# Per-step answers of a recurrent cell leave PSUM in two full copies per half tile, and DMA moves their four diagonal blocks, instead of four copies of 32 rows

## The edit

The questions write their 16 columns into the bank with the block index s outermost, so that the columns of two blocks lie together. ScalarE moves each half in two copies of 128 rows by 256 elements into a new SBUF tile `ANS`. SyncE then starts four DMA transfers, each of 32 rows, from the diagonal blocks of `ANS` to `SQ`. The silu waits for these four; the wait for the old contents of `SQ` moves from ScalarE to SyncE. The last question of each half is written two slots earlier.

```diff
--- before.py
+++ after.py
@@ -124,10 +124,10 @@
 
 def ask_at(b):
 
-    return 2 * (BATCH * b + BATCH + 7)
-
-
-TAKES = ((81, 83, 85, 87), (15, 17, 19, 21))
+    return 2 * (BATCH * b + BATCH + 7) - (2 if b % PER_HALF == PER_HALF - 1 else 0)
+
+
+ANSWERS_AT = ((81, 83), (15, 17))
 CELL_SILU, CELL_PRODUCT, CELL_MATMUL, CELL_SUM = (91, 25), (95, 27), 28, 29
 SUMS_AFTER = 39
 INPUTS_DVE = (83, 87, 91, 103, 107, 111)
@@ -219,6 +219,8 @@
         acc = [acc_ps[:, 0:D], acc_ps[:, D:2 * D]]
         turned_ps = ps("turned_ps")
         asked_ps = ps("asked_ps")
+        answers_of = asked_ps.rearrange("p (s t g) -> p s t g", s=4, t=HALF)
+        ANS = sb("ANS", [P, 4, HALF, G])
         kq_ps = ps("kq_ps")
         vb_ps = ps("vb_ps")
 
@@ -247,7 +249,8 @@
         delta_done, outer_done, u_done, s_done = (sem(s) for s in (
             "delta_done", "outer_done", "u_done", "s_done"))
         decayed_done = [sem("decayed_done0"), sem("decayed_done1")]
-        turned, turned_copied, asked, sq_taken = (sem(s) for s in ("turned", "turned_copied", "asked", "sq_taken"))
+        turned, turned_copied, asked, answers_copied = (sem(s) for s in ("turned", "turned_copied", "asked", "answers_copied"))
+        answers_in = [sem("answers_in0"), sem("answers_in1")]
         osilu_done, co_done, y_done, x2_done = (sem(s) for s in (
             "osilu_done", "co_done", "y_done", "x2_done"))
 
@@ -300,7 +303,19 @@
                              (WV[:], w_v), (WB[:], w_beta), (WO[:], w_out.rearrange("(h p) d -> p h d", h=2))):
                 sp.dma_start(dst, src).then_inc(weights_in, 16)
 
+            def answers(j, half):
+                if j > 0:
+                    sp.wait_ge(co_done, 2 * (j - 1) + half + 1)
+                for s in range(4):
+                    rows = slice(N * s, N * s + N)
+                    if s % 2 == 0:
+                        sp.wait_ge(answers_copied, 2 * (2 * j + half) + s // 2 + 1)
+                    sp.dma_start(SQ[rows, HALF * half:HALF * half + HALF, :].rearrange("p t g -> p (t g)"),
+                                 ANS[rows, s, :, :].rearrange("p t g -> p (t g)")).then_inc(answers_in[half], 16)
+
             def iteration(k):
+                if there(k - 2):
+                    answers(k - 2, 1)
                 if there(k + 2) and there(k):
                     sp.wait_ge(sums_done, k + 1)
                     sp.sem_inc(carried, 1)
@@ -313,6 +328,8 @@
                     for b in range(B):
                         sp.dma_start(out[b, bass.ds((k - 3) * STEPS, STEPS), :],
                                      X1OUT[k % 2][b * STEPS:(b + 1) * STEPS, 1, :]).then_inc(out_stored[k % 2], 16)
+                if there(k - 1):
+                    answers(k - 1, 0)
                 if there(k):
 
                     sp.wait_ge(pd, (k + 1) * PD)
@@ -486,11 +503,11 @@
                 if b == 0:
                     pe.wait_ge(queries_placed, G * (j + 1))
                 if b % PER_HALF == 0 and j + b > 0:
-                    pe.wait_ge(sq_taken, 4 * (2 * j + b // PER_HALF))
+                    pe.wait_ge(answers_copied, 2 * (2 * j + b // PER_HALF))
                 pe.wait_ge(turned_copied, 2 * (j * NBATCH + b + 1))
                 for i in range(BATCH):
                     t = b * BATCH + i
-                    ins = pe.matmul(asked_ps[:, 16 * (t % HALF):16 * (t % HALF) + 16], ST[:, b % 2, i, :],
+                    ins = pe.matmul(answers_of[:, :, t % HALF, :].rearrange("p s g -> p g s"), ST[:, b % 2, i, :],
                                     QBLK[:, j % 2, t, :, :], start=True, stop=True)
                 ins.then_inc(asked, 1)
 
@@ -580,17 +597,15 @@
                 act.wait_ge(y_done, j + 1)
                 act.copy(XX[(j + 3) % 2][:, 1, :], y_ps).then_inc(x2_done, 1)
 
-            def take(j, half, s):
+            def copy_answers(j, half, pair):
 
                 act.wait_ge(asked, j * NBATCH + PER_HALF * (half + 1))
-                if j > 0 and s == 0:
-                    act.wait_ge(co_done, 2 * (j - 1) + half + 1)
-                rows = slice(N * s, N * s + N)
-                act.copy(SQ[rows, HALF * half:HALF * half + HALF, :],
-                         asked_ps[rows, :].rearrange("p (t g s) -> p t g s", g=G, s=4)[:, :, :, s]).then_inc(sq_taken, 1)
+                blocks = slice(2 * pair, 2 * pair + 2)
+                act.copy(ANS[:, blocks, :, :].rearrange("p s t g -> p (s t g)"),
+                         answers_of[:, blocks, :, :].rearrange("p s t g -> p (s t g)")).then_inc(answers_copied, 1)
 
             def cell_silu(j, half):
-                act.wait_ge(sq_taken, 4 * (2 * j + half + 1))
+                act.wait_ge(answers_in[half], 16 * 4 * (j + 1))
                 act.activation(SQS[:, HALF * half:HALF * half + HALF, :], SQ[:, HALF * half:HALF * half + HALF, :],
                                ACT.Silu).then_inc(osilu_done, 1)
 
@@ -669,11 +684,11 @@
                         for half in range(2):
                             if there(j) and 2 * STEPS * k + slot == absolute(j, copies_at(b)[half]):
                                 turned_copy(j, b, half)
-                for s in range(4):
-                    if there(k - 1) and slot == TAKES[0][s]:
-                        take(k - 1, 0, s)
-                    if there(k - 2) and slot == TAKES[1][s]:
-                        take(k - 2, 1, s)
+                for pair in range(2):
+                    if there(k - 1) and slot == ANSWERS_AT[0][pair]:
+                        copy_answers(k - 1, 0, pair)
+                    if there(k - 2) and slot == ANSWERS_AT[1][pair]:
+                        copy_answers(k - 2, 1, pair)
                 if there(k - 2) and slot == CELL_SILU[1]:
                     cell_silu(k - 2, 1)
                 if there(k - 1) and slot == CELL_SILU[0]:
```

## The computation

```python
# _L0_attn_ref, called on layernorm(x); x is (2, 1024, 128), h = 8 heads, n = 32
def _reference_tuple_inner(x, W_in, W_k, W_v, W_q, W_beta, b_beta, W_out):
    ...
    def step(S, inp):
        k, v, q, beta = inp
        kn = k / (jnp.linalg.norm(k, axis=-1, keepdims=True) + 1e-06)
        retrieved = jnp.einsum('bhij,bhj->bhi', S, kn)
        delta = v - retrieved
        S = jnp.tanh(beta[..., None] * S + delta[..., None] * kn[..., None, :])
        Sq = jnp.einsum('bhij,bhj->bhi', S, q)
        out = Sq * jax.nn.silu(Sq)
        return (S, out)
    S_final, outs = jax.lax.scan(step, S0, (k_all, v_all, q_all, beta_all))
    cell_out = outs.transpose(1, 0, 2, 3).reshape(b, t, h * n)
    y = jnp.einsum('btm,dm->btd', cell_out, W_out)
    return (y, S_final)
...
x = x + 0.5 * _L0_ffn_ref(_layernorm(x, axis=-1), ...)   # 64 experts, top 8, and a shared one
x = x + _L0_attn_ref(_layernorm(x, axis=-1), ...)
x = x + 0.5 * _L0_ffn_ref(_layernorm(x, axis=-1), ...)
```

## Baseline

| | |
|---|---|
| median of 3 runs | 1588.89 us (1588.05 to 1590.27) |
| the profiled execution | 1589.91 us, span 1588.1 us |
| VectorE (DVE) busy | 1477.1 us, 93% of the span |
| ScalarE (ACT) busy | 1402.4 us, 88% |
| TensorE (PE) busy | 1312.6 us, 83% |
| DMA, mean over the span | 51 GB/s |
| `SQ` copies (L589) | 128, busy 32.6 us in all |

### One profiled run, no edit

How to read it: one execution, slowest core, us unless ns; L and a number is a source line. 1 busy time by engine, 2 the same in 40 slices (tenths; PEclk the granted TensorE clock), 3 DMA queues, 4 the chain that set the end, 5 groups by cost and what they waited for, 6 DMA issues and landing times.

```text
span 1588.1 us, 40634 instructions
## 1 busy us (share of the span) xinstructions
PE 1312.6 (83%) x8252; PEld 1136.3 (72%) x8252; DVE 1477.1 (93%) x14359; ACT 1402.4 (88%) x5827; POOL 92.2 (6%) x176
## 2 busy tenths in 40 slices
PE   6678888888888888888888888888888888878877
PEld 6577777777767777776776777777677777667776
DVE  4699999999999999999999999999999999999983
ACT  3599899999999999999999999999999999999882
POOL 1100000000000000000000000000000000000000
PEclk9697699999999999999999999999999999998798
DMA  6504114050410405041040504104050410405000
GB/s 134 115 4 94 22 29 89 5 114 5 94 22 25 94 5 114 4 92 23 22 97 5 114 4 91 26 15 104 5 114 2 90 29 10 107 4 114 4 4 2
DMA packets 43499, 81.27 MB, mean 51 GB/s; under 512 B 23856, under 2 KB 32880, under 8 KB 37104
## 3 DMA queue, kind: packets, MB, share of 16 engines
q1 hardware_dynamic: 43248, 78.67, 22.5%
HBM read 75.43 MB, written 3.21 MB: 50 GB/s over the span
## 4 chain that ended last, share of the span: by engine, by line
DVE 74%; PE 11%; ACT 8%; issue 7%; POOL 0%; DVEq 0%; POOLq 0%; ACTq 0%
DVE PR L886 25%; DVE UU L905 17%; DVE WT L899 10%; DVE HG L848 8%; DVE QS L894 7%; ACT QS L657 3%; DVE DEL L886 3%; PE up L421 2%; PE acc_ps L442 2%; PE asked_ps L493 2%; ACT SR L664 2%; PE up L422 2%; ACT SQ L589 1%; PE turned_ps L481 1%; ACT HS L565 1%
## 5 line engine op out<-in xcount | busy, mean ns | idle before, releaser
L886 DVE CUSTOM_DVE_ANT_0 PR<-SR,KB 128x33 f32<-128x33 f32 x4096 | 621.9, 189 | 13.4 <-ACT SR L664 7.3
L664 ACT ACTIVATE SR<-UU 128x64 f32<-128x64 f32 x2048 | 523.7, 256 | 67.2 <-DVE UU L905 19.1
L657 ACT ACTIVATE QS<-SR,BN 128x32 f32<-128x32 f32 x2048 | 551.1, 318 | 23.6
L421 PE MATMUL up<-XT,WU 128*128 128x256 f32 (+1 forms) x1152 | 370.0, 405 | 189.8 <-DVE HG L848 186.4
L905 DVE TENSOR_TENSOR UU<-QS,WT 128x64 f32<-128x64 f32 x2048 | 451.4, 220 | 28.8 <-ACT QS L657 15.4
L899 DVE TENSOR_TENSOR WT<-KB,DEL 128x64 f32<-128x64 f32 x2048 | 448.2, 219 | 0.4 <-issue 0.2
L421 PEld LDWEIGHTS up<-XT,WU 128*128 128x128 f32 x1152 | 183.2, 200 | 268.4 <-DVE HG L848 261.6
L442 PE MATMUL acc_ps<-WD,HG 128*128 128x128 f32 x2048 | 338.8, 281 | 10.8 <-DVE HG L848 10.7
L442 PEld LDWEIGHTS acc_ps<-WD,HG 128*128 128x128 f32 x2048 | 315.6, 196 | 39.0 <-DVE HG L848 18.3
L886 DVE DVE_READ_ACCUMULATOR2_ANT DEL<- 128x1 f32 x4096 | 339.5, 83 | 0.9 <-issue 0.4
L422 PE MATMUL up<-CT,SEL 128*128 128x256 f32 (+1 forms) x1152 | 320.2, 361 | 0.0
(11 more groups left out here) (99 smaller groups left out, 662.8 us busy)
## 6 DMA issues: line engine op xcount, KB each, us to landing
KB<-key_rows SPq DMA_DIRECT2D x192, 264.0 KB, 9.7
KB<-key_rows SPq DMA_DIRECT2D x64, 198.0 KB, 3.7
KB<-key_rows SPq DMA_DIRECT2D x64, 66.0 KB, 2.1
key_rows<-KT SPq DMA_DIRECT2D x32, 66.0 KB, 2.2
WU<-in_w_up SPq DMA_DIRECT2D x4, 512.0 KB, 6.8
WD<-in_w_down SPq DMA_DIRECT2D x4, 512.0 KB, 7.5
XX<-in_x SPq DMA_DIRECT2D x32, 32.0 KB, 2.1
out_y<-X1OUT SPq DMA_DIRECT2D x32, 32.0 KB, 1.9
```

Source lines behind the costliest of these rows:

```text
L421: pe.matmul(to[:, cols], WU[:, e, :, :], XT[p % 2][:, both, :], start=True, stop=True)
L657: ins = act.activation(QS[:, 1, :, hh], half_of(SR, (t - 1) % RING, 1).rearrange("p (j g) -> p g j", g=2)[:, hh, :], ACT.Identity, scale=B ...
L664: act.activation(half_of(SR, t % RING, h), UU[:, h, :, :].rearrange("p j g -> p (j g)"), ACT.Tanh).then_inc(s_done, 1)
L886: ins = dve.tensor_tensor_reduce(PR[:, g, :], rows_of(SR, (t - 1) % RING, h)[:, hh, :], rows_of(KB, t, h)[:, hh, :], 1.0, 0.0, ALU.mult, A ...
```

## Timing with the edit

Run time went down by 0.96%.

The changed kernel takes 1573.83 us (median of 4 runs, 1571.55 to 1576.52), the kernel before 1589.10 us (4 runs, 1588.05 to 1590.27). The ratio is 0.9904 with a 95% interval of 0.9891 to 0.9916: 15.3 us, or 1.0%, faster, and outside the predicted range of 1581.0 to 1591.0 us.

What follows compares the result with a forecast made beforehand. The prediction took VectorE to bound the kernel during the recurrence, busy for 87.28 of 89.00 us. It summed 1588.9 - 4.8 (iterations) + 2.0 (tail) = 1586.1 us, with a range of 1581.0 to 1591.0 us.

Steps and rivals of the forecast that it cites:

- pricing the copies by their mean durations: ScalarE, each half: four copies of 255 ns out, two of 356 ns in, 0.31 us less, 9.9 us over 32 halves.
- Most of it is off the path: Recurrence: most of the 9.9 us ScalarE saves wins no time, since VectorE is the limit there.
- the first half's end: The exception, where the chain passes a copy of answers and VectorE waits for ScalarE; gain 0.3 us in each of 16 iterations.
- the earlier question: Takes away some of the 7.8 us that copies of answers waited for TensorE; no size of its own.
- the 1.72 us between them: VectorE's idle time in an iteration taken as 89.00 us; all that relieving other engines could win.
- my whole gain of 4.8 us: Recurrence: 0.3 us in each of 16 iterations, 4.8 us in all.
- The tail: After the recurrence nothing hides the transfers: copies save 0.3 us, four transfers add about 2.3 us; 2.0 us slower, once.
- The way to the other side: Second half's transfers issue late, recurrence waits up to half a microsecond per iteration: about 1594 us; slower by over 0.2%: 0.15.
- the 5.6 us from second copy to silu: Iterations: eight slots of about 0.7 us, against a landing of about 1.9 us, so the transfer should be hidden.

## Looking back

### Why the prediction was wrong

**The main cause of the 15.3 us was not in the forecast.** A ScalarE copy of 32 rows that starts at partition 32, 64 or 96 doesn't overlap its neighbours, which start at partition 0; three of the four copies per half tile were of this kind. In the trace such a copy starts 0.02 us behind the end of the instruction ahead, and the next starts 0.02 us behind its own end, where others overlap by about 0.09 us on each side. With the four small copies kept, at their size and their slots, but all reading rows 0 to 31 into a tile of their own (the cell's answers left out), the kernel took 1571.81 us against 1588.40 us: 16.6 us. The rest of the gain is the last question of each half, written two slots earlier (a slot is half a step, and an iteration of 64 steps has 128): alone it gave 4.7 us. The changed kernel without it was still 8.6 us faster than the kernel before, with a tail that is 4.5 us longer, so that the copies are worth about 13 us in the recurrence. The Trainium skill states for VectorE (page "VectorE: DVE Perf Modes", section "Two Vector instructions with no wait between them") that an instruction is held until all earlier ones have finished when it starts in another group of 32 partitions than the last one that read, or wrote, the same memory. These traces show the like on ScalarE. The Trainium skill's page "ScalarE: Activation LUTs" (section "What ACT_TABLE_LOAD costs") gives an overlap of about 93 ns for back-to-back ACTIVATEs. The copies here agree, with 0.09 to 0.10 us.

**The step that failed: pricing the copies by their mean durations.** I took 4 x 255 ns off and put 2 x 356 ns on, 0.31 us per half. The right price is the distance between the neighbours' starts. From the tanh to the scaling, a small copy at another partition took 0.57 us and a full copy 0.42 us, where 0.28 us pass when nothing stands between them (806.88 to 807.16 us in the trace of the changed kernel). So a small copy at another partition cost 0.29 us and a full one, with eight times the elements, 0.14 us. A small copy of rows 0 to 31 overlapped, and cost 0.03 us. A half costs 3 x 0.29 = 0.87 us before and 2 x 0.14 = 0.28 us after, 0.6 us less, twice the 0.31 us; over 32 halves that would be 19 us, and about 13 us of it came through. That the rest was off the path is likely, and not shown. Fewer copies were not the reason: four copies of 128 rows by 128 elements per half, all from partition 0, took 1574.76 us, and two of 256 elements 1573.83 us.

**"Most of it is off the path" was wrong, and so was the place.** I gave the gain to the first half's end alone, since the chain passed a copy of answers there, 0.3 us in each iteration. It was right about that place in kind (0.45 us from slot 84 to 90), but the second half's end gave more, 0.81 us by slot 24, of which the earlier question gives about 0.3 us. The profile's windows had hidden it: VectorE was 87.28 us busy in a stretch of 89.00 us, and I read the 1.72 us between them as all that could be won. (Nor is 89.00 us a whole iteration, which takes 92.4 us there.) But VectorE's instructions overlap too: where none waits, the product `WT` starts 0.14 us behind an addition `UU` that is under way for 0.22 us. One that comes up to 0.08 us late leaves no idle time and only lengthens the busy time. Of the 1.00 us by which an iteration became shorter in the mean, 0.59 us were busy time, with the same instructions, and only 0.41 us idle time.

**The earlier question was named but folded in.** I said that it takes away "some of the 7.8 us" for which ScalarE's copies waited for TensorE, and gave it no term of its own. Alone it made the kernel 4.7 us faster (1583.74 against 1588.40 us), and the changed kernel without it took 1579.76 us. That is as large as my whole gain of 4.8 us.

**The tail was right in kind and too small.** I forecast 2.0 us for the transfers that nothing hides there, in the stretch behind the last addition of the recurrence; that tail grew by 4.5 us. The landing was near the 1.9 us that I took, 1.75 us for the last and 1.8 us in the median, but SyncE issues the four one behind the other, 0.5 to 0.6 us each, so that 4.04 us pass from copy to silu where 1.13 us did. That is 2.9 us. With the blocks of this one half copied straight out of PSUM, without DMA, the tail fell by 3.2 us, and the kernel took 1570.91 us where the kernel before took 1590.14 us. The 1.3 us that stay go with TensorE's clock: the last transposes and questions took 4.36 us at a granted clock of 0.50 in place of 3.21 us at 0.73. Why the clock falls sooner was not tried.

**The way to the other side happened, but in few iterations.** I had warned that SyncE, waiting for the next tile's keys, would issue the second half's transfers late. In all but the last they do go out late, 2.4 to 3.6 us behind the start of the first copy, and in 13 of 15 they land in time, but narrowly. I had set a landing of 1.9 us against the 5.6 us from second copy to silu; with the late start and the four issues in a row the last one landed 4.7 to 5.3 us behind the second copy. The silu waited three times in all, 4.9 us, of which 3.4 us are the tail's; the other two waits, in two iterations, gave back 1.2 and 0.4 us at slots 27 and 28. It did not come near the 8 us of that rival. In one more iteration, the second of all, the changed kernel gave back 1.6 us between slots 30 and 84; it gains nothing with the copies of rows 0 to 31 either, where there is no transfer, so the transfers are not its cause, which stays open.

### What to carry to other kernels

Price an instruction on a busy in-order engine by the distance between its neighbours' starts, with and without it, not by its duration: a row range that starts at another partition than its neighbours' cost 0.29 us here, where a copy of eight times the elements from partition 0 cost 0.14 us. Don't take the idle time of the engine that bounds the kernel as the most that can be won, since an engine that is kept waiting also loses overlap, and that shows as busy time. And look at the last pass by itself: a transfer hidden in every iteration costs its issues and its landing once at the end.

### What the runs showed of the hardware

- ScalarE overlapped neighbours of different operations and row counts where all start at partition 0 and none waits: 32 rows (0.24 us long, 0.31 us from `SR` to `QS` with it between), 64 rows and 128 rows alike. Of the query placements in the kernel before, each of 64 rows by 256 elements, the ones that start at row 0 overlap and the ones that start at row 64 don't, so it is not the count of 32 rows that matters:

```profile
801.61 0.26 ACT L664 ACTIVATE SR<-UU 128x64 f32<-128x64 f32 x1
801.77 0.46 ACT L613 ACTIVATE QBLK<-kq_ps,MASK 64x256 f32<-64x256 f32 x1
802.13 0.53 ACT L657 ACTIVATE QS<-SR,BN 128x32 f32<-128x32 f32 x2
...
804.44 0.26 ACT L664 ACTIVATE SR<-UU 128x64 f32<-128x64 f32 x1
804.72 0.47 ACT L613 ACTIVATE QBLK<-kq_ps,MASK 64x256 f32<-64x256 f32 x1
805.21 0.54 ACT L657 ACTIVATE QS<-SR,BN 128x32 f32<-128x32 f32 x2
```

- Four takes in a row at partitions 0, 32, 64 and 96 in the tail start 0.26 to 0.28 us apart, no closer than their length. Whether two instructions in a row that both start at 32 would overlap, and whether the rows read or the rows written decide it, was not tried.
- The transfers of 16 KB from SBUF to SBUF, four in a row on SyncE's queue, took a median of 0.59 us each to issue, one behind the other, and 1.8 us to land (0.51 to 1.61 us and 1.7 to 3.0 us over the 128).
